# Shared-key attention in units of half a batch's queries, with pairs of exponentials added on GpSimd before the row sums

## The edit

A unit is now half a batch's queries with all its keys, so there are eight units in place of four batches. The list is made by slots: in each slot stands one `first` step and one `second` step, the second pass of a unit 40 slots behind its own first pass. The norms of batch 1, and the turning of the experts' weights, move from ahead of the first pass into these slots. First-pass products have three PSUM banks of their own, and second-pass products share three with everything else, where before each group had two. GpSimd adds the exponentials of two key tiles, and only that sum is multiplied by ones (`sums`), after every second tile. In `values` the four products with V now follow each other directly. Projections are copied out of PSUM by ScalarE and no longer by VectorE; `split`, which writes queries and keys as high and low parts, moves from VectorE to GpSimd. There are twelve buffers of exponentials in place of eight.

```diff
--- before.py
+++ after.py
...
+SCORES, BEHIND, LAG, POWERS, ADDED = DHEADS * TILES, 8, 3, 12, 8
...
+    at = {}
+
+    def put(slot, *step):
+        at.setdefault(slot, []).append(step)
+
+    for b in range(BATCH):
+        begin = 2 * SCORES * (b - 1) + 4 if b else -64
+        for n in range(6):
+            put(begin + 3 * n, "norm", b, *divmod(n, 3))
+        for c in range(CHUNKS):
+            put(begin + 19 + 2 * c, "turn_x", b, c)
+            put(2 * SCORES * b - 15 + 2 * c, "turn_k", b, c)
         for t in range(TILES):
...
+            put(begin + 23 + 2 * t, "project", b, t)
+        put(begin + 40, "split", b)
+    put(-46, "weights")
+    put(3, "router")
+    for n, (k, lo) in enumerate((k, lo) for k in range(3) for lo in range(0, EXPERTS + 1, 4)):
+        put(5 + 4 * n, "expert", k, lo)
+    for u in range(CHUNKS * BATCH):
+        base = SCORES * u
         for g in range(DHEADS):
...
+            put(base - 11 + 2 * g, "turn_q1", u, g)
+            for n in range(TILES):
+                put(base + TILES * g + n, "first", u, g, *divmod(n, TPB))
+        for h in range(2):
+            put(base + (h + 1) * SCORES // 2, "shift", u, h)
+            for g in range(2):
+                put(base + (h + 1) * SCORES // 2 + 3 + 2 * g, "turn_q2", u, 2 * h + g)
+        base += SCORES + BEHIND
+        for k in range(TILES):
             for g in range(DHEADS):
...
+                put(base + DHEADS * k + g, "second", u, k, g)
+                if k % 2:
+                    put(base + DHEADS * k + g, "add", u, k, g)
+            put(base + DHEADS * (k + 1) - 1 + LAG, "values", u, k)
+            if k % 2:
+                put(base + DHEADS * (k + 2) - 1 + LAG, "sums", u, k)
+        put(base + SCORES + LAG, "take", u)
+        put(base + SCORES + LAG + 4, "finish", u)
+        put(base + SCORES + LAG + 10, "conclude", u)
+    rank = dict(shift=-1, take=0, finish=0, first=1, second=2, sums=3, values=4)
+    order = []
+    for slot in sorted(at):
+        order.extend(sorted(at[slot], key=lambda step: rank.get(step[0], 5)))
...
-    score, side = cycle((0, 1)), cycle((2, 3))
+    side = cycle((3, 4, 5))
     number, slot = chip.place(order, dict(
-        second=score, **{kind: side for kind in ("weights", "router", "expert", "turn_x", "project", "turn_k",
-                                                 "turn_q1", "first", "turn_q2", "conclude")}))
-    seconds = [step for step in order if step[0] == "second"]
-    end_of_first = {step[1]: step for step in order if step[0] == "first"}
+        first=cycle((0, 1, 2)), **{kind: side for kind in ("second", "weights", "router", "expert", "turn_x", "project",
+                                                           "turn_k", "turn_q1", "turn_q2", "conclude")}))
...
+        qx, kx = [sb(f"qx{n}", [TILES, DHEADS, P], F32R) for n in range(2)], sb("kx", [TILES, 1, P], F32R)
+        q1, q2 = ([sb(f"{label}_{n}", [DHEADS, BANK], F32R) for n in range(2)] for label in ("q1", "q2"))
+        prob = [sb(f"prob{n}", [BANK]) for n in range(POWERS)]
+        added = [sb(f"added{n}", [BANK]) for n in range(ADDED)]
+        ot, sums = ([sb(f"{label}{n}", [BANK]) for n in range(2)] for label in ("ot", "sums"))
...
                 if kind == "values":
-                    k, c = step[2:]
+                    k, b = step[2], i // CHUNKS
                     q.wait_ge(sem["v_copied"], b + 1)
-                    q.wait_ge(sem["copied"], b)
+                    q.wait_ge(sem["taken"], i)
                     for g in range(DHEADS):
-                        at, powered = slot["second", b, k, c, g]
-                        p, part = prob[(number["second", b, k, c, g] - 1) % 8], slice(ROWS * g, ROWS * (g + 1))
+                        at, powered = slot["second", i, k, g]
                         q.wait_ge(emptied[at], powered)
-                        e.matmul(banks[6 + c][part, :], v[b % 3][:, k, :], p[:, :], start=k == 0, stop=k == TILES - 1,
-                                 skip_group_check=True, tile_position=(0, ROWS * g))
-                        made = e.matmul(banks[4 + c][part, :], chip.ones[:, 0:ROWS], p[:, :], start=k == 0,
+                    powers = [prob[(number["second", i, k, g] - 1) % POWERS] for g in range(DHEADS)]
+                    for g, p in enumerate(powers):
+                        made = e.matmul(banks[6][ROWS * g:ROWS * (g + 1), :], v[b % 3][:, k, :], p[:, :], start=k == 0,
                                         stop=k == TILES - 1, skip_group_check=True, tile_position=(0, ROWS * g))
                     made.then_inc(sem["valued"], 1)
+                if kind == "sums":
+                    k = step[2]
+                    q.wait_ge(sem["copied"], i)
+                    q.wait_ge(sem["added"], number["add", i, k, DHEADS - 1])
+                    for g in range(DHEADS):
+                        p = added[(number["add", i, k, g] - 1) % ADDED]
+                        made = e.matmul(banks[7][ROWS * g:ROWS * (g + 1), :], chip.ones[:, 0:ROWS], p[:, :], start=k == 1,
+                                        stop=k == TILES - 1, skip_group_check=True, tile_position=(0, ROWS * g))
+                    made.then_inc(sem["summed"], 1)
...
+                if kind == "project":
+                    q.wait_ge(filled[n], use)
+                    q.wait_ge(sem["v_copied"], i)
+                    e.copy(qkv[:, step[2], :], banks[n][:, 0:width]).then_inc(emptied[n], 1)
...
+                    if j >= POWERS:
+                        before = seconds[j - POWERS]
+                        q.wait_ge(sem["valued"], number["values", *before[1:3]])
+                        q.wait_ge(sem["added"], number["add", before[1], before[2] | 1, before[3]])
+                    e.activation(prob[j % POWERS][:, :], banks[n], ACT.Exp, scale=scale).then_inc(emptied[n], 1)
+                if kind == "take":
+                    q.wait_ge(sem["valued"], number[end_of_values[i]])
+                    if i > 1:
+                        at, concluded = slot["conclude", i - 2]
+                        q.wait_ge(filled[at], concluded)
+                    e.copy(ot[i % 2][:, :], banks[6]).then_inc(sem["taken"], 1)
                 if kind == "finish":
-                    q.wait_ge(sem["valued"], number[end_of_values[b]])
-                    if b:
-                        at, concluded = slot["conclude", b - 1, CHUNKS - 1]
-                        q.wait_ge(filled[at], concluded)
-                        q.wait_ge(sem["finished"], b)
-                    for c in range(CHUNKS):
-                        cols = slice(BANK * c, BANK * (c + 1))
-                        e.copy(sums[:, cols], banks[4 + c])
-                        made = e.copy(ot[:, cols], banks[6 + c])
-                    made.then_inc(sem["copied"], 1)
+                    q.wait_ge(sem["summed"], number[end_of_sums[i]])
+                    if i > 1:
+                        q.wait_ge(sem["finished"], i - 1)
+                    e.copy(sums[i % 2][:, :], banks[7]).then_inc(sem["copied"], 1)
...
+        def gpsimd_():
+            e, q, chain = nc.gpsimd, chip.gpsimd, chip.pool_chain
...
+                if step[0] == "add":
+                    i, k, g = step[1:]
+                    j = number[step] - 1
+                    for tile in (k - 1, k):
+                        at, powered = slot["second", i, tile, g]
+                        q.wait_ge(emptied[at], powered)
+                    if j >= ADDED:
+                        q.wait_ge(sem["summed"], number["sums", *adds[j - ADDED][1:3]])
+                    p = [prob[(number["second", i, tile, g] - 1) % POWERS][:, :] for tile in (k - 1, k)]
+                    e.tensor_tensor(added[j % ADDED][:, :], *p, ALU.add).then_inc(sem["added"], 1)
+                if step[0] == "split":
+                    b = step[1]
+                    for t in range(TILES - 3, TILES):
+                        at, projected = slot["project", b, t]
+                        q.wait_ge(emptied[at], projected)
                     q.wait_ge(sem["cleared"], 1)
                     if b:
                         at, turned = slot["turn_k", b - 1, CHUNKS - 1]
                         q.wait_ge(filled[at], turned)
                     split("hlh", heads(D, 1), kx, sem["k_split"])
...
+                    if b > 1:
+                        at, turned = slot["turn_q2", CHUNKS * (b - 1) - 1, DHEADS - 1]
                         q.wait_ge(filled[at], turned)
...
+                        e.memset(extra(qx[b % 2]), 0.0).then_inc(*chain.step())
+                    split("hhl", heads(0, DHEADS), qx[b % 2], sem["q_split"])
                     if b > 2:
...
+                        q.wait_ge(sem["valued"], number[end_of_values[CHUNKS * (b - 2) - 1]])
                     e.tensor_copy(v[b % 3][:, :, :], qkv[:, :, D + DDIM:width]).then_inc(sem["v_copied"], 1)
...
```

(124 more changed lines are left out.)

129 lines of the change are left out of this document (31 added, 98 removed).

## The computation

```python
def _L1_ffn_ref(X, g1, g2, Wq, Wkc, Wvc, Wo, ...):
    nx = _rmsnorm(X, g1)
    Q = (nx @ Wq.T).reshape(B, S, H, dk).transpose(0, 2, 1, 3)
    Kc = nx @ Wkc.T
    Vc = nx @ Wvc.T
    scores = jnp.einsum('bhsd,btd->bhst', Q, Kc) * scale
    attn = jax.nn.softmax(scores, axis=-1)
    out = jnp.einsum('bhst,btd->bhsd', attn, Vc)
    out = out.transpose(0, 2, 1, 3).reshape(B, S, d) @ Wo.T
    X = X + out
    ...
```

## Baseline

| what | us |
|---|---|
| time before, median of 3 (lowest to highest) | 5859.84 (5857.14 to 5869.02) |
| the profiled execution's own time, and its span | 5864.79, 5863.5 |
| busy over the span: PE, VectorE, ScalarE, GpSimd | 5263.8, 4840.2, 3367.6, 2711.0 |
| window 5190 to 5230 of the trace: PE busy, VectorE busy, granted clock | 36.99, 30.95, 0.50 |
| window 5350 to 5400: PE, VectorE, ScalarE, GpSimd busy, granted clock | 45.19, 33.87, 17.82, 0.00, 0.97 |
| window 5550 to 5600: PE, VectorE, ScalarE busy, granted clock | 39.89, 3.21, 25.59, 0.99 |
| window 5235 to 5600: idle of PE before first-pass products until a maximum was taken | 20.6 |
| same window: idle of PE before second-pass products until an exponential was taken | 10.2 |

### Its profile

How to read it: one execution, slowest core, us unless ns; L and a number is a source line. 1 busy time by engine, 2 the same in 40 slices (tenths; PEclk the granted TensorE clock), 3 DMA queues, 4 the chain that set the end, 5 groups by cost and what they waited for, 6 DMA issues and landing times.

```text
span 5863.5 us, 116253 instructions
## 1 busy us (share of the span) xinstructions
PE 5263.8 (90%) x45400; PEld 3105.7 (53%) x45400; DVE 4840.2 (83%) x10830; ACT 3367.6 (57%) x6188; POOL 2711.0 (46%) x3219
## 2 busy tenths in 40 slices
PE   5999996899999999999999999999986999878878
PEld 2333334566666665666666666666653555434345
DVE  5999968899989998999899989999954777566455
ACT  1787883566656665666566656666642666524522
POOL 2121006667766776777677767777631111000024
PEclk6999998999999999999999999999985999869989
DMA  0000002000000000000000000000000000000000
GB/s 21 1 1 1 1 1 65 12 8 9 23 12 8 8 23 12 9 8 23 12 9 8 24 10 13 9 8 12 3 3 22 2 2 2 15 1 1 1 1 15
DMA packets 46646, 61.58 MB, mean 11 GB/s; under 512 B 11260, under 2 KB 33602, under 8 KB 45202
## 3 DMA queue, kind: packets, MB, share of 16 engines
q1 hardware_dynamic: 46098, 54.14, 3.1%
HBM read 25.17 MB, written 4.19 MB: 5 GB/s over the span
## 4 chain that ended last, share of the span: by engine, by line
PE 34%; DVE 33%; ACT 8%; POOL 5%; issue 4%; SPq 0%; DMA 0%; ACTq 0%; DVEq 0%; POOLq 0%
DVE b_cross L1207 4%; PE psum L1002 4%; PE psum L934 3%; POOL x L1370 3%; DVE b_norm L1215 3%; DVE x L1203 3%; PE psum L942 3%; PE psum L464 3%; DVE b_stat L1247 2%; PE psum L987 2%; PE psum L1042 2%; ACT x L1073 2%; DVE c_top L588 2%; PE psum L971 2%; DVE b_rot L1203 2%
## 5 line engine op out<-in xcount | busy, mean ns | idle before, releaser
L1002 PEld LDWEIGHTS psum<-b_w_vo,b_mixed 128*128 128x128 f32 x6144 | 785.7, 196 | 174.9 <-issue 167.6
L1370 POOL TENSOR_TENSOR x<-x,b_norm 128x512 f32<-128x512 f32 x576 | 588.3, 1042 | 610.9 <-DVE b_norm L1238 610.9
L934 PE MATMUL psum<-b_w_qk,b_xst 128*128 128x512 f32 x1536 | 829.7, 623 | 20.9 <-DVE b_cross L1207 18.7
L1002 PE MATMUL psum<-b_w_vo,b_mixed 128*128 128x128 f32 x6144 | 846.0, 282 | 0.0
L588 DVE TENSOR_REDUCE a_top<-psum 128x1 f32<-128x512 f32 x1024 | 637.2, 682 | 91.2 <-PE psum L435 89.4
L538 ACT ACTIVATE a_prob<-psum 128x512 f32<-128x512 f32 x1024 | 556.4, 602 | 137.6 <-PE psum L451 130.1
L1093 ACT ACTIVATE b_prob<-b_prob 128x512 f32<-128x512 f32 x384 | 236.7, 628 | 566.8 <-DVE b_prob L1256 566.5
L1073 ACT ACTIVATE x<-psum 128x512 f32<-128x512 f32 x768 | 462.4, 602 | 115.3 <-DVE b_norm L1215 100.2
L1207 DVE TENSOR_TENSOR b_cross<-psum,b_table 128x512 f32<-128x512 f32 x768 | 520.9, 678 | 0.0
L588 DVE TENSOR_REDUCE c_top<-psum 128x1 f32<-128x512 f32 (+3 forms) x768 | 383.9, 550 | 155.2 <-PE psum L435 152.9
L1361 POOL TENSOR_TENSOR x<-x,b_cross 128x256 f32<-128x256 f32 x576 | 417.9, 726 | 184.7 <-DVE b_cross L1207 184.6
(11 more groups left out here) (320 smaller groups left out, 11112.9 us busy)
## 6 DMA issues: line engine op xcount, KB each, us to landing
b_prev<-b_xs_x SPq DMA_DIRECT2D x24, 384.0 KB, 3.5
b_w_qk<-in_L_ffn_Wqkv SPq DMA_DIRECT2D x6, 1024.0 KB, 7.9
b_shifted_x<-y SPq DMA_DIRECT2D x24, 224.0 KB, 2.5
b_shifted_f<-y SPq DMA_DIRECT2D x24, 224.0 KB, 2.5
b_w_v<-in_L_ffn_Wqkv SPq DMA_DIRECT2D x6, 512.0 KB, 7.5
b_w_o<-in_L_ffn_Wo SPq DMA_DIRECT2D x6, 512.0 KB, 9.4
b_prev<-b_xs_x SPq DMA_DIRECT2D x24, 112.0 KB, 3.4
x<-in_L_attn_x SPq DMA_DIRECT2D x4, 512.0 KB, 6.0
```

The lines of the kernel that those rows point to most:

```text
L934: e.matmul(banks[n], xst_of(l, b)[:, P * t:P * (t + 1)], w_qk[l % 2][:, BANK * c:BANK * (c + 1)], start=True, stop=True).then_inc(filled[n ...
L1002: made = e.matmul(banks[n][:, 0:D], mixed[:, h, :], w_vo[l % 2][:, h, :], start=h == 0, stop=h == 2 * PAIRS - 1)
L1370: e.tensor_tensor(rh, rh, bcast(norm[i % 2][:, 1, HPC * c:HPC * (c + 1)], 2, LDIM), ALU.mult).then_inc(sem["scaled"], 1)
```

## Measured

Run time went down by 1.7%.

The changed kernel takes 5767.0 us (median; 5757.63 to 5774.69), beside 5864.43 us for the kernel before on the same chip: a ratio of 0.9829, 95% interval 0.9801 to 0.9857, 97 us less. The profiled execution spans 5773.4 us, 90.1 us less than the one of before. I had forecast 5814 us and a gain of 46 us, so the direction was right and the gain twice as large.

What follows compares the result with a forecast made beforehand. TensorE was taken to bound the attention once both passes run, a serial lead-in before that. Gains of 27 (sums), 12 (norms) and 12 (first products) less 5 made 46 us: 5814 us, range 5787 to 5850.

Steps and rivals of the forecast that it cites:

- TensorE bounds this attention once both passes run: Attention with both passes running: TensorE needs 5.09 us from one values step to the next, VectorE 2.75 us for four maxima.
- Halving the sums gives 27 us: Row sums on TensorE: 32 of 64 steps, each holding it some 0.86 us, go, for 27 us gained.
- The additions stay off the path: GpSimd's additions, 1.04 us each, four in eight slots of about 1.2 us, fill under half its time and delay nothing.
- The lead-in: Serial stage ahead of both passes: 12 us from batch 1's norms, 12 from fewer first products, less about 5 added.
- the norm of batch 1 moved behind the first products: Lead-in: batch 1's norms and projections leave the path, about 20 us earlier, 8 coming back as VectorE's work; 12 us gained.
- 5 us at the start: Finer joints and a slower split of batch 0 on GpSimd add about 5 us.
- half the first products ahead of the second pass: Before the second pass: 32 instead of 64 first products, done at full clock in 14 us rather than 26; 12 us gained.
- The rival: GpSimd additions near 3 us, or held behind a split, free exponentials' buffers too late: 5880 us; chance of slower 0.08.

## Afterwards

### Why the prediction was right in its direction and wrong in its size

The forecast was a gain of 46 us, 5814 us; the gain was 97 us, to 5767 us.

**The main cause, which the forecast left out, is the third PSUM bank.** TensorE writes each product into a bank of PSUM, and VectorE or ScalarE must have read it before the bank is written again; banks used in turn make a ring. In the kernel before, the first-pass products with the turnings and projections had a ring of two banks, and the second-pass products two. In the changed kernel each of its two groups has three. Put back to two each, alone, the kernel took 5819.8 us, ratio to the kernel before 0.9914 instead of 0.9829: 50 us. With the row sums put back on TensorE as well it took 5847.1 us (0.9964), where with the sums alone put back it took 5775.2 us (0.9832): there the banks are worth 77 us. The intervals of two such ratios leave 14 to 24 us of doubt on a difference. TensorE walks one list in order, so when the ring of the next product is full it stands, though the other pass has free banks. Cut to two one at a time, the ring of the first pass cost 14 us, which is within the doubt, and the ring that ScalarE empties 34 us. The groups are not quite those of the kernel before (the turnings changed sides), so 50 and 77 us, and the split between the two rings, are those of the new grouping.

**The step that failed: "TensorE bounds this attention once both passes run", with 5.09 us from one `values` step (the products with V) to the next taken as TensorE's work.** The forecast compared 5.09 us with the 2.75 us that VectorE needs for four maxima and concluded that VectorE was out of it; for the third banks, which the change brings, it had no term at all. Both times were right as totals. But in those 5.09 us four pairs of products took 3.22 us, with stops of 0.3 to 0.4 us for VectorE at the first-pass products; in a like place of the kernel with the third bank they take 2.04 us. Engines only about half used (VectorE was busy 192.9 us and ScalarE 178.1 us of 362.2) set the pace, by the time they took to hand back a bank.

**"Halving the sums gives 27 us" was near as a quantity of TensorE's work and missed as a term of the gain.** The forecast had it from steps of about 0.86 us, 32 of which go. Such a step does take 0.86 to 1.0 us in the chains of waits, and TensorE's busy time in the second-pass stretch was 20.2 us less than with the sums wholly on TensorE. Yet with the sums put back the kernel took the same time within the doubt (5775.2 us, ratio 0.9832 against 0.9829). The additions take back what the halving gives: with the additions made and not used, and every product with ones done, the kernel took 5783.0 us; with half the products and no additions (the exponentials of every second key tile are then left out of the sums) it took 5742.3 us; and as it stands 5762.0 us, all on one chip. So the halving saves 21 us, and the additions cost 20. With two banks in each group the halving together with its additions was worth 29 us (0.9914 against 0.9964), close to the 27 forecast: the term fitted the rings of the kernel before, and lost its worth with the third bank. How much of the saving the additions took back there was not tried.

**"The additions stay off the path" failed.** GpSimd hardly ever came late: TensorE's products waited 1.3 us for it in all. But VectorE's own work on SBUF waits for an addition that is under way: the scaling of a norm's tile took 534 ns instead of 278, the subtraction that writes the shift 696 instead of 185, and VectorE's busy time in the stretch grew by 21.8 us to 224.0 us. Of 14 such subtractions seven began inside an addition, took 1.20 us and ended 0.03 to 0.04 us after it; the six that met none took 0.17 us. The first pass waits for VectorE, and TensorE's wait for the maxima grew from 20.8 to 35.3 us, so this is on the path. The forecast counted GpSimd's time as if the two engines had nothing in common. The Trainium skill, page "SBUF — State Buffer", section "Who interferes with whom", says that VectorE and GpSimd share one pair of ports, held as an exclusive lock, and that VectorE needs it in its two-port modes or, against a GpSimd instruction that reads SBUF, with two inputs in SBUF, while reductions never do. The trace agrees, though it does not show the mode: casts, scalings and two-input operations that met an addition grew, the maxima stayed at 682 to 686 ns, and the addition of a PSUM operand to `y` at 683 to 685 ns. The 128x8 operations of the norms' inverse root kept their 168 ns because none of them met an addition.

**The lead-in** was put at 12 us for the norm of batch 1 moved behind the first products, less 5 us at the start, and 12 us net for half the first products ahead of the second pass (26 us gone, 14 us coming back later). Ahead of the second pass that makes 33 us; 43.9 us were measured. The parts came out otherwise. Norm and projections of batch 1 put back ahead of the first pass left the kernel no slower (5752.4 us, ratio 0.9795), and the second pass began no later, so that part was worth nothing: the norm between the products keeps VectorE and stalls TensorE, whose granted clock was 0.74 in those slots against 1.00 without it. From the first product to the second pass, 59.4 us became 25.8 us once the norm stood ahead again: 34 us for half the products, the experts' turnings moved away, the third bank and what else changed there. The bank's part is some 5 us (39.2 us became 44.2 with two banks). With two banks and the sums on TensorE, what is left of the change is the units, the slots, the lead-in, the twelve buffers of exponentials and the work moved off VectorE, and that kernel was 21 us faster than the one before (0.9964, 0.9948 to 0.9980). Its attention was 37.0 us shorter up to the second pass, 26.4 us longer from there to the last product with V, which has 24 more first-pass products, and 6.1 us shorter behind it. The forecast for these together was 19 us. That the sum was near is partly luck, as its parts were not; how the 21 us divide between units, slots and moved work was not measured.

Together, in ratios to the kernel before and taken in this order: the rest of the change 0.0036 (21 us), the banks 0.0132 (77 us), halved sums and additions together 0.0003 to 0.0007 (2 to 4 us), which makes the 0.0171 to 0.0175 measured. With the sums ahead of the banks it is 21, 29 and 50 us: the two overlap.

The rival, that slow additions free the exponentials' buffers too late, was not met: ScalarE was never held by them; the harm went through VectorE. The additions are slower than assumed (1.29 us against 1.04) because the price was read from a multiplication by a repeated factor; an addition of this size among the experts took 1.27 us in the kernel before.

### What to carry to other kernels

Before an engine is called the bound of a loop, look at the gaps inside the loop in order of time: many short waits of 0.3 to 0.4 us for the engine that empties PSUM, in a ring of two, can mean a buffer too few and not work, and here a third bank was worth more (50 to 77 us) than the halved sums (at most 29). When work moves to GpSimd, price it on VectorE as well: an addition of two SBUF tiles held up scalings, casts and two-input operations of VectorE, and the additions cost as much (20 us) as they saved on TensorE (21 us). Take a price from a row whose line does the same operation on the same kind of operands. A burst of VectorE's work put between products that VectorE must read costs its own time and some of TensorE's clock; ahead of them it was not dearer.

### What the runs showed of the hardware that was not expected

- Small VectorE instructions grow most, in proportion, beside GpSimd. The tile view of the changed kernel (min/median/max in ns) shows a 128x8 cast and a 128x8 subtraction that take 174 ns at their shortest and up to 1.7 us; the longest, a cast of 1.73 us, ended with a subtraction of GpSimd's `split` (2.40 us from 5193.93) and not with an addition:

```profile
L1722 DVE CAST d_qx<-d_top x16: 174/357/1731, 5167.9 to 5477.3; 128x8 fp32r<-128x8 f32 x16
L1724 DVE TENSOR_TENSOR d_qx<-d_top,d_qx x16: 173/238/1203, 5168.1 to 5477.7; 128x8 fp32r<-128x8 f32 x16
```

- Halving work on TensorE and adding work on GpSimd left the time the same but lowered the granted clock of the second-pass stretch from 0.96 to 0.93: of the 20.2 us that TensorE saved, 14.5 went into a longer wait for the maxima (35.3 us instead of 20.8). With the halving and no additions it was 0.96.
- A GpSimd addition of two plain 128x512 tiles took 1.28 us (median) where it wrote a third buffer and 1.27 us where it wrote over one of its inputs (the experts). In the second layer a multiplication of the same size, whose second input repeats one factor for each head, took 1.04 us; whether the repeated input or the operation makes the difference was not tried.
